# 208 expert tiles for 224: sixteen of them shared by two experts' halves, in column groups of TensorE

### Which function is being tuned?

```python
E, M, TOPK = 32, 176, 6
scores = jax.nn.sigmoid(xf @ w_router)
# group-limited top-6 gives topk_idx, combine[t, e] is the score where e was picked, else 0
g = jnp.einsum('th,ehm->etm', xf, gate_w)
u = jnp.einsum('th,ehm->etm', xf, up_w)
eo = jnp.einsum('etm,emh->eth', jax.nn.silu(g) * u, down_w)
routed = jnp.einsum('te,eth->th', combine, eo)
shared = jax.nn.silu(xf @ sh_gate_w) * (xf @ sh_up_w) @ sh_down_w
return x + routed + shared
```

### What was edited?

Of 208 tiles, 192 are plain. The other sixteen stand at position 4 of the first sixteen rounds of eight; each holds 64 rows of one expert in its first half and 64 rows of another in its second. TensorE computes the halves in two column groups (output partitions 0 to 63 and 64 to 127). Weights of the second half's expert are copied within SBUF into fixed buffers by four DMAs a round, issued by ScalarE at positions 0, 1, 2 and 3. The second half's rows are added into a third accumulator, which is zeroed in the first phase and loaded and added in the tail. The table is longer, and it is made in three pieces between other work. In the tail, five loads of sums may be under way instead of four, VectorE's order of sums and hidden products differs, and the last block's products go to banks of their own.

```diff
+MIXED, MIX_AT = E // 2, 4
+PLAIN = T * TOPK // P
+NT = PLAIN + MIXED
-SUMS = 4
+SUMS = 5
+ACCS = 3
...
# SyncE, first phase, in each span
+                sp.dma_start(acc_d[2][bass.ds(i * (T // NSPAN), T // NSPAN), :].rearrange("(t p) d -> p t d", p=P),
+                             bc(zeros[:], 1, T // NSPAN // P)).then_inc(zeroed, 16)
...
# SyncE, the loop
+                        if mixed and s == MIX_AT:
...
+                            sp.dma_start(xe[z][0:HALF, :], rows_d[bass.ds(rows[0], HALF), :]).then_inc(row_loaded[z], 16)
+                            sp.dma_start(xe[z][HALF:P, :], rows_d[bass.ds(rows[1], HALF), :]).then_inc(half_loaded, 16)
...
+                            sp.dma_start(other_token[:], rows_d[bass.ds(rows[1], HALF), D - 1:ROW].bitcast(U32))\
+                              .then_inc(half_loaded, 16)
+                            continue
...
# SyncE, the tail
-                    for n, dst in enumerate((s0, s1)):
+                    for n, dst in enumerate((s0, s1, s2)):
                         sp.dma_start(dst[k], rows_of(acc_d[n], k)).then_inc(sums_loaded[k % SUMS], 16)
...
# GpSimd
+                        if mixed and s == MIX_AT:
+                            pool.indirect_dma_start(
+                                acc_d[s % 2][:, :],
+                                bass.IndirectOffsetOnAxis(ap=token[s][0:HALF], axis=0),
+                                ye[z][0:HALF], None, compute_op=ALU.add).then_inc(added[z], 16)
...
+                            pool.indirect_dma_start(
+                                acc_d[2][:, :],
+                                bass.IndirectOffsetOnAxis(ap=other_token[:, 1:2], axis=0),
+                                ye[z][HALF:P], None, compute_op=ALU.add).then_inc(half_added, 16)
+                            continue
...
# ScalarE
+                def half_rest(h, e):
+                    act.dma_start(half_rests[h], wd[0:MR, bass.ds(e, 1), 1, :].rearrange("p o d -> p (o d)"))\
+                       .then_inc(half_weights, 16)
...
                         nc.scalar.activation(sg[p][:], pb[:, 2 + p, 0:M + 1], ACT.Sigmoid).then_inc(sg_made[p], 1)
+                        if mixed and s == 0:
+                            e = expert_of(r, 1)
+                            if first:
+                                act.wait_ge(y_ready[early[-1][1]], FREE + early[-1][0] + 1)
+                            else:
+                                apart(act, ye_ready[0], use(r - 1, MIX_AT) + 1, passed)
+                            act.dma_start(other_gu, wgu[:, bass.ds(e, 1), :, :].rearrange("p o k c -> p (o k) c"))\
+                               .then_inc(half_weights, 16)
+                        if mixed and s == 1:
+                            act.dma_start(other_main, wd[:, bass.ds(e, 1), 0, :].rearrange("p o d -> p (o d)"))\
+                               .then_inc(half_weights, 16)
+                        if mixed and s == 2:
+                            half_rest(1, e)
+                        if mixed and s == 3:
+                            half_rest(0, expert_of(r, 0))
...
# VectorE, the tail
+                    nc.vector.tensor_tensor(s0[k], s0[k], s1[k], ALU.add).then_inc(accs_added, 1)
+                    dve.wait_ge(accs_added, k + 1 + max(0, k - (NBLK - LATE)))
+                    return nc.vector.tensor_tensor(s0[k], s0[k], s2[k], ALU.add)
...
# TensorE, gate_up
+                    if mixed:
+                        pe.wait_ge(half_weights, 16 * HALF_WEIGHTS * (r + 1))
+                        for k in range(KD):
+                            nc.tensor.matmul(pb[0:HALF, 2 + p, 0:WIDE], xeT[p][:, k, 0:HALF],
+                                             wgu[:, bass.ds(e, 1), k, :].rearrange("p o c -> p (o c)"),
+                                             start=(k == 0), stop=(k == KD - 1), skip_group_check=True)
+                            ins = nc.tensor.matmul(pb[HALF:P, 2 + p, 0:WIDE], xeT[p][:, k, HALF:P], other_gu[:, k, :],
+                                                   start=(k == 0), stop=(k == KD - 1), skip_group_check=True)
+                        ins.then_inc(gu_ready[p], 1)
+                        return
...
# TensorE, down_main
+                    if mixed:
+                        nc.tensor.matmul(pb[0:HALF, 6 + p, 0:D], hT[p][:, 0:HALF],
+                                         wd[:, bass.ds(e, 1), 0, :].rearrange("p o d -> p (o d)"),
+                                         start=True, stop=False, skip_group_check=True)
+                        nc.tensor.matmul(pb[HALF:P, 6 + p, 0:D], hT[p][:, HALF:P], other_main,
+                                         start=True, stop=False, skip_group_check=True)
+                        return
...
# TensorE, down_rest
+                    if mixed:
+                        for h in range(2):
+                            ins = nc.tensor.matmul(pb[HALF * h:HALF * (h + 1), 6, 0:D],
+                                                   hT[1][0:MR, P + HALF * h:P + HALF * (h + 1)], half_rests[h],
+                                                   start=False, stop=True, skip_group_check=True)
+                        ins.then_inc(ye_ready[0], 1)
...
# TensorE, late_down
-                    else:
-                        pe.wait_ge(so_made, NBLK - LATE + 2 * (m - 1))
```

More of the change, by code:

```diff
@@ L36 @@
 NROWS = E * REGION + P
-NTILES = (T * TOPK + E * (P - 1)) // P
 UNROLL = 8
 SLOTS = 4
-NT = -(-NTILES // UNROLL) * UNROLL
+MIXED, MIX_AT = E // 2, 4
+PLAIN = T * TOPK // P
+NT = PLAIN + MIXED
+assert NT % UNROLL == 0 and 2 * P * PLAIN + 2 * P * MIXED >= 2 * (T * TOPK + E * (HALF - 1))
+ROWS_AT, EXPERTS_AT, HALF_ROWS_AT, HALF_EXPERTS_AT = 0, NT, 2 * NT, 2 * NT + 2 * MIXED
+LISTED = 2 * NT + 4 * MIXED
+HALF_ROWS, HALF_WEIGHTS = 2, 4
 WIDE = 2 * M + 1
@@ L74, in moe_block_kernel @@
     x2nT_d = nc.dram_tensor("x2nT_d", [P, KD, T], F32)
-    acc_d = [nc.dram_tensor(f"acc{n}_d", [T + P, D], F32) for n in range(2)]
+    acc_d = [nc.dram_tensor(f"acc{n}_d", [T + P, D], F32) for n in range(ACCS)]
     with ExitStack() as ctx:
@@ L449, in _ @@
             sp.wait_ge(consts_made, 1)
-            for n in range(2):
+            for n in range(ACCS):
                 sp.dma_start(acc_d[n][T:T + P, :], zeros[:]).then_inc(zeroed, 16)
@@ L1162, in phase_b @@
         wd = t1("wd", [P, E, 2, D])
-        jj_i = t1("jj_i", [P, 2], I32)
-        jj = t1("jj", [P, 2])
-        jj_rows = t1("jj_rows", [P, 2])
+        jj_i = t1("jj_i", [P, 3], I32)
+        pos_i = t1("pos_i", [P, 3], I32)
+        jj = t1("jj", [P, 4])
+        odd = t1("odd", [P, 1])
         cnt = t1("cnt", [P, E + 1])
[L1167 to L1170, removed]
-        onesE = t1("onesE", [P, E])
[L1172 to L1178, removed]
+        halves_i = t1("halves_i", [P, E], I32)
+        part_n = t1("part_n", [P, E], I32)
+        fulls_of = t1("fulls_of", [P, E])
+        ends = t1("ends", [P, 2, E])
+        half_at = t1("half_at", [P, E + 1])
+        steps = t1("steps", [P, 2, E])
+        onesE = t1("onesE", [P, E])
+        more = t1("more", [P, 1])
+        before = t1("before", [P, 4, E])
+        expert = t1("expert", [P, 4])
+        tile_at = t1("tile_at", [P, 4])
+        inside = t1("inside", [P, 4])
+        table = t1("table", [P, 6])
+        spill = t1("spill", [P, 2])
+        table_i = t1("table_i", [1, 512], I32)
         xe = [g["route"]["xp"][0][s // ST][:, s % ST, :] for s in range(SLOTS)]
@@ L1342, in make_table @@
+                link(nc.vector.tensor_copy(table[:, 0:2], tile_at[:, 0:2]))
+                link(nc.vector.tensor_copy(table[:, 2:4], expert[:, 0:2]))
                 nc.vector.memset(cnt[:, 0:1], 0.0).then_inc(table_made, 1)
@@ L1391, in _ @@
             hidden(0, 1, 2)
-            make_table()
+            lay_lists()
             for i, s in EARLY[2:-1]:
@@ L1395, in _ @@
                 take_output(*before_it(i, s))
-                for n in range(1, 3):
-                    hidden(i, s, n)
                 if (i, s) == EARLY[2]:
-                    read_table()
+                    count_halves()
+                hidden(i, s, 1)
+                if (i, s) == EARLY[2]:
+                    make_table()
+                hidden(i, s, 2)
+            read_table()
             for n in range(3):
@@ L1444, in _ @@
                 gate_up(i, s, 1)
-                gate_up(i, s, 2)
[L1446 to L1450, removed]
+                if (i, s) == EARLY[3]:
+                    pe.wait_ge(table_made, 1)
+                    for n, at, few in ((0, ROWS_AT, P), (1, ROWS_AT + P, NT - P), (2, EXPERTS_AT, P),
+                                       (3, EXPERTS_AT + P, NT - P), (4, HALF_ROWS_AT, 2 * MIXED),
+                                       (5, HALF_EXPERTS_AT, 2 * MIXED)):
+                        ins = nc.tensor.matmul(pb[0:1, 7, at:at + few], table[:, n:n + 1], ident[:, 0:few],
+                                               start=True, stop=True)
+                    ins.then_inc(table_turned, 1)
```

(69 more changed lines are left out.)

153 lines of the change are left out of this document (103 added, 50 removed).

### What does the profiler show before the change?

One profiled execution on the slowest core, in us unless ns is written; L12 is line 12 of the kernel. 1 busy time (PEld: TensorE's weight loads), 2 busy tenths in 40 slices (PEclk: granted clock), 3 DMA queues, 4 the chain that ended last, 5 costly groups with the idle time before them and its releaser, 6 DMA issues.

```text
span 1054.7 us, 24300 instructions
## 1 busy us (share of the span) xinstructions
PE 1015.6 (96%) x6140; PEld 687.8 (65%) x6141; DVE 567.9 (54%) x1858; ACT 389.5 (37%) x1018; POOL 542.5 (51%) x448
## 2 busy tenths in 40 slices
PE   7999999999999879999999999999999999999997
PEld 6776776767777536566666666666666666666644
DVE  3557676576765655344554544445545454545445
ACT  2444535445354221123343333333333334333310
POOL 2000637356373557416666666666666666666620
PEclk9999999999999999999999999999999999999999
DMA  8223637366373568747667677666677777776679
GB/s 243 62 67 99 200 107 221 119 178 200 104 219 99 182 198 232 221 128 117 121 118 119 119 120 120 118 122 116 119 121 122 118 119 120 119 120 119 98 189 329
DMA packets 147457, 151.93 MB, mean 144 GB/s; under 512 B 15360, under 2 KB 139232, under 8 KB 147424
## 3 DMA queue, kind: packets, MB, share of 16 engines
q0 software_dynamic: 41472, 54.65, 31.0%
q1 hardware_dynamic: 98624, 89.95, 29.3%
q10 hardware_dynamic: 7328, 6.90, 2.5%
HBM read 75.44 MB, written 76.01 MB: 144 GB/s over the span
## 4 chain that ended last, share of the span: by engine, by line
PE 55%; DMA 1%; DVE 1%; issue 0%; SPq 0%; ACT 0%; DVEq 0%
PE banks L1764 25%; PE banks L1773 9%; PE banks L1778 6%; PE banks L1752 6%; PE banks L1790 3%; PE banks L1808 3%; PE banks L1823 2%; DMA acc_d<-ys 0%; DMA wd<-in_L_ffn_down_w 0%; DMA xp<-rows_d 0%; DVE ys L1688 0%; PE banks L1781 0%; SPq L1533 0%; DVE wgu L1706 0%; DVE wgu L1724 0%
## 5 line engine op out<-in xcount | busy, mean ns | idle before, releaser
L1605 POOL DMA_INDIRECT acc_d<-ye,token x224 | 349.2, 1559 | 223.9 <-DMA acc_d<-ye,token 98.3
L259 POOL DMA_INDIRECT rows_d<-xp,slots x192 | 186.2, 970 | 236.5 <-issue 155.1
L1764 PE MATMUL banks<-wgu,xeT 128*128 x896 | 304.3, 462 | 0.0
L1764 PEld LDWEIGHTS banks<-wgu,xeT 128*128 128x128 f32 x896 | 153.5, 191 | 48.6 <-issue 0.2
L1669 DVE COPY token<-xp 128x1 uint32<-128x1 uint32 x224 | 34.5, 154 | 261.4 <-ACT sg L1634 261.4
L1619 ACT ACTIVATE xeT<-banks 128x256 f32<-128x256 f32 x224 | 85.8, 383 | 159.3 <-PE banks L1752 154.5
L1634 ACT ACTIVATE sg<-banks 128x177 f32<-128x177 f32 x224 | 71.5, 319 | 182.7 <-PE banks L1764 182.7
L1773 PE MATMUL banks<-wd,hT 128*128 x448 | 134.1, 381 | 0.0
L948 PE MATMUL banks<-xnT,wqk 128*128 128x256 f32 x512 | 118.0, 382 | 0.0
L1674 DVE SCALAR_TENSOR_TENSOR hp<-hg,sg,banks 128x176 f32<-128x176 f32 x336 | 103.1, 335 | 8.0
L948 PEld LDWEIGHTS banks<-xnT,wqk 128*128 128x128 f32 x512 | 95.1, 190 | 16.8 <-issue 5.2
(11 more groups left out here) (208 smaller groups left out, 1155.8 us busy)
## 6 DMA issues: line engine op xcount, KB each, us to landing
xp<-rows_d SPq DMA_DIRECT2D x224, 128.5 KB
wgu<-acc_d SPq DMA_DIRECT2D x16, 512.0 KB, 8.4
wgu<-in_L_ffn_gate_w SPq DMA_DIRECT2D x16, 352.0 KB
wgu<-in_L_ffn_up_w SPq DMA_DIRECT2D x16, 352.0 KB
wd<-in_L_ffn_down_w SPq DMA_DIRECT2D x112, 48.0 KB
rows_d<-pad_row SPq DMA_DIRECT2D x8, 514.0 KB, 10.1
xt<-in_L_attn_x SPq DMA_DIRECT2D x16, 256.0 KB, 3.5
xr<-in_L_attn_x SPq DMA_DIRECT2D x16, 256.0 KB, 3.7
```

What stands on the lines that cost most here:

```text
L259: pool.indirect_dma_start(R["rows_d"][:, :], bass.IndirectOffsetOnAxis(ap=R["slots"][:, p, b * ST + t, k:k + 1], axis=0), R["xp"][p][b][:, ...
L1605: pool.indirect_dma_start(acc_d[s % 2][:, :], bass.IndirectOffsetOnAxis(ap=token[s][:], axis=0), ye[z][:], None, compute_op=ALU.add).then_ ...
L1764: ins = nc.tensor.matmul(pb[:, 2 + p, 0:WIDE], xeT[p][:, k, :], wgu[:, bass.ds(e, 1), k, :].rearrange("p o c -> p (o c)"), start=(k == 0), ...
```

### How long did it take before?

| | |
|---|---|
| time, median of 3 runs | 1060.1 us (1059.38 to 1060.22) |
| profiled execution, own time | 1056.76 us |
| its span | 1054.7 us |
| mean granted clock of TensorE | 0.997 |
| TensorE busy | 1015.6 us (96%) |
| VectorE busy | 567.9 us (54%) |
| GpSimd busy | 542.5 us (51%) |
| ScalarE busy | 389.5 us (37%) |

### Faster or slower?

Run time went up by 5.4%.

The change made the kernel slower: 1117.7 us (median of 4, 1114.0 to 1122.3) against 1060.2 us (median of 4, 1059.4 to 1062.0), a ratio of 1.054 with a 95% interval of 1.050 to 1.058.

A forecast was written before the change was run, and what follows sets the result against it. The prediction took the expert loop, where TensorE never idles, to bound the time. It summed 1060.1 - 38.4 (fewer tiles) + 26 (mixed tiles) + 6 (tail) + 2 (zeroing, lists) = 1055.7 us, predicting 1055 us, range 1034 to 1071 us.

The forecast's parts named there:

- Sixteen tiles fewer save 38.4 us: Expert loop: a pair of tiles starts every 4.80 us, so a tile costs 2.40 us and sixteen fewer save 38.4 us.
- A mixed tile costs 1.6 us more than a plain one, 26 us together: Mixed tiles in the expert loop: lost overlap and a stall for the last copy, 1.6 us sixteen times, 26 us given back.
- lost overlap in the column groups: Mixed tiles: gate-up, down and rest products double in number on half the columns each, estimated at 0.5 us per tile.
- a stall of 1.1 us for the last weight copy: Before the mixed gate-up: copy issued 0.4 us late behind the sigmoid, landing in 2.2 us; TensorE stands still about 1.1 us.
- 1.54 us of other work: TensorE's other work between one gate-up's end and the next one's start, set against the last copy's landing: 1.54 us.
- The tail loses 6 us: Tail: eight more 512 KB loads for the third accumulator, 11 us of transfer, partly absorbed; 6 us lost.
- looser windows: Tail: the last 15 us, with a DMA share of 0.82, were to absorb some of the 11 us transfer.
- the wait of TensorE ahead of the last block's products: Tail: a TensorE wait that the new order was to drop, absorbing some of the 11 us transfer; no separate size.
- Zeroing and the list arithmetic cost 2 us: Ahead of the loop: zeroing the third accumulator and the longer list arithmetic on VectorE may cost 2 us.
- The strongest way to the slower side: Mixed tiles: last copy lands a microsecond later, behind larger copies and row loads; 16 us more, about 1071 us.

### Why was the prediction wrong?

It said 1055 us in a range of 1034 to 1071, with a chance of 0.62 for faster; the kernel took 1117.7 us. The main cause of the measured outcome is that each mixed tile made TensorE wait twice for small transfers that other engines issued late. One is the last of the four weight copies (48 KB), the other the 0.5 KB load of the token numbers of the second half's rows. With that copy issued one tile earlier and the tokens' load taken out of TensorE's way, and nothing else changed, the kernel took 1076.2 us, 41 us less.

**Sixteen tiles fewer save 38.4 us: right.** A tile took 2.41 us over the whole loop before, 16 x 2.41 = 38.6 us, and in the changed kernel's plain rounds TensorE is as fully busy as before (100.0 us of the 100 from 900 us on).

**A mixed tile costs 1.6 us more than a plain one, 26 us together: the step that failed.** The prediction added 0.5 us of lost overlap in the column groups to a stall of 1.1 us for the last weight copy, and put everything else at nothing. It cost 5.4 us, 85.7 us together: the loop took 584.7 us, where 207 plain tiles take 499.0 us. The loops of the profiled executions give the parts, each edit made on top of those ahead of it (one execution each, so the smaller ones are uncertain by a few us):

| what was taken away | loop from, to, us | worth, us |
|---|---|---|
| the waits for the last copy and for the tokens | 584.7, 543.3 | 41.4 |
| VectorE's wait at the end of the mixed rounds | 543.3, 538.5 | 4.8 |
| the bytes of the weight copies | 538.5, 535.9 | 2.6 |
| their issue in ScalarE's stream | 535.9, 518.9 | 17.0 |
| left over 207 plain tiles (499.0 us), for the most part the column groups' products (16 x 1.16 = 18.6) | 518.9, 499.0 | 19.9 |

- *The last copy.* The prediction had it behind the sigmoid and against 1.54 us of other work, and forecast a stall of 1.1 us. The mechanism was right, its size was not: TensorE waited 1.8 us, 29.2 us in sixteen times. The 1.54 us held (615.45 to 616.99). From the end of the gate-up ahead, the issue came 0.9 us later and not 0.4, and the products could start 2.6 us after the issue and not 2.2 (616.37 to 618.99). With this copy issued one tile earlier, and nothing else changed, the kernel took 1090.2 us. The Trainium skill, in "DMA: Bandwidth & Descriptors", section "Anatomy of one DMA — SWDGE (gpsimd) path", gives a DMA that GpSimd issues a fixed cost of about 2.0 us, whatever its size. This copy was issued by ScalarE, so the rule isn't tested here; its 2.6 us from issue to use, for 48 KB, are of that size.
- *The tokens' load.* The prediction left it out. A buffer of 0.5 KB that is freed only when a scatter has landed stood in front of TensorE's turn of the mixed rows: 19.8 us of waits in fifteen rounds. Taking it out alone brought 33.7 us (1117.7 to 1084.0). With it gone the wait for the last copy shrank from 29.2 to 21.5 us, and the granted clock of 0.5 that had followed the two waits in two of the rounds did not come back.
- *ScalarE's stream.* The prediction counted only the lateness of the last copy, and not what an issue costs the engine that makes it. Each of the four issues takes 0.54 to 0.58 us of ScalarE's sequencer, with register loads and, for the first, a wait around it. In the changed kernel ScalarE's copies of the hidden rows came up to 1.60 us behind the sigmoid's start and not 0.21; with the last two issues in a row, as they stand once the last copy is issued a tile earlier, up to 2.06 us, so that edit adds some of this cost itself. With those waits and VectorE's (below) mended and the copies cut to 2 columns the kernel took 1068.3 us, and without copies after the first round 1052.2 us: 16 us for issues that carried almost no bytes, of which up to 2.6 us may belong to the small copies' own slower issue. What the issue, the register load and the wait are worth apart is not shown.
- *The column groups.* Forecast 0.5 us a tile. In the kernel that copies weights in the first round only, a mixed round takes 20.36 us in most rounds against 19.2 us, so 1.16 us; half of that is that the mixed tile's 48-row products no longer run beside its neighbour's (1.21 us from the first of them to the next turn of rows, against 0.64 us). In the kernel with the last copy issued earlier and the tokens' load apart, making only the column-group products plain brought 1076.2 us to 1064.9 us, 0.7 us a tile, so there part of the cost is hidden behind the other delays. The two halves themselves do run side by side: their records start 10 ns apart, and from the start of the mixed gate-up to TensorE's next product it is 1.34 us against 1.19 us for a plain one. The Trainium skill, in "TensorE: Matmul & The Clock Gate", section "Part 3: Packing small matmuls — row/col tiling", has products in distinct column groups run concurrently; by that rule the trace agrees for the halves.
- *The end of the mixed rounds.* VectorE's one wait there, not in the prediction, cost about 7 us in its stretch (207.4 us with it and 200.6 us without): 3.3 us of idle TensorE, and 6.8 us at a granted clock of 0.5. The table has 4.8 us, as the mixed rounds of the two executions differ by 2 us the other way.

**The tail loses 6 us: the right term, too small.** It lost 11.1 us. The 11 us of transfer was computed rightly, and then half of it was set against looser windows. But the DMA engines were full (share 1.09 at 361 GB/s), and the stretch from the first load of the sums to the end grew by 11.2 us, as much as the transfer. Nor did the wait of TensorE ahead of the last block's products go: 2.2 us before, 2.5 us after, now for a hidden product of VectorE. No run changed the tail alone, so that the transfer is the cause is argued from these sizes.

**Zeroing and the list arithmetic cost 2 us: about right.** The loop began 3.1 us later, and in the profiled executions of the other eight variants 0.3 to 3.9 us later; one new wait of TensorE for VectorE, 2.0 us, is in that stretch.

**The strongest way to the slower side** was named as the last copy landing a microsecond later, 1071 us. It did cost 0.7 us a tile more than thought. But of the 66 us between forecast and profile (61.3 and the 4.4 it was to gain), at least 36.6 come from what the prediction had not listed: 12.2 for the tokens' wait and the slow clock (41.4 - 29.2, although 4.7 us of the 29.2 us stayed), 4.8 for the end of the mixed rounds, 2.6 for the bytes and 17.0 for the issues. With the waits mended and all copies kept, the best kernel took 1071.0 us, still 1.1% over the kernel before (ratio 1.008 to 1.014). Only with the copies left out after the first round too, so that later second halves use the wrong expert's weights, did it fall to 1052.2 us, 0.8% under the kernel before.

### What carries over to other kernels?

When one tile in eight gets extra transfers, list for each new semaphore who waits, what the issuing queue is itself waiting for at that point, and what a late arrival leaves of the slack: here a single buffer of 0.5 KB cost more than the halved products. Put a transfer's issue one stage ahead of the last moment, and count its issue time in the stream of an engine whose results the bottleneck waits for; here the issues cost some 16 us and the bytes about 3. A saving of 38 us spread over sixteen places is gone when each of these places waits 3 us.

### What was not expected of the hardware?

- The waits were not additive: taken out alone they brought 27.4 and 33.7 us, together 41.4 us.
- In rounds with the same pair of waits (1.3 and 1.8 us, some 5 us apart) the granted clock fell from 1.0 to 0.5, that is from 2.4 to 1.2 GHz, for 3.4 us in two rounds and not in the other thirteen; each fall cost about 1.5 us (25.76 us against 24.2 us). During the single wait of 3.3 us that ended at 856.8 us it fell too, for 6.8 us.
- Issuing a copy of 2 columns cost ScalarE's stream no less than one of 353: 0.71 us for 256 short rows, 0.54 us for the same rows in full.
